# Expert rows in two parts, the last group routed between expert tiles, queries and keys left unfolded

**Profile.** The page is one execution under the profiler, slowest core; times in us unless marked ns, Lnnn a source line. Parts: engine busy times, 40 slices in busy tenths (PEclk is TensorE's granted clock), DMA queues, the critical chain, the costliest instruction groups (busy, mean ns, idle before and its releaser), DMA issues. The chain is left out here.

```text
span 971.4 us, 32438 instructions
## 1 busy us (share of the span) xinstructions
PE 874.3 (90%) x10928; PEld 744.2 (77%) x10928; DVE 738.2 (76%) x2217; ACT 629.0 (65%) x1352; POOL 498.1 (51%) x584
## 2 busy tenths in 40 slices
PE   6899999999999999999999999999856999999800
PEld 5688788888888888888888888888645888888700
DVE  3887678798988979898897988887764666666437
ACT  2678586786777777687677778668503665556525
POOL 3713355363745537364453646534363777777720
PEclk7999999999999999999999999999966999999955
DMA  8100101010110101001010110000013333333259
GB/s 270 55 15 10 36 14 39 5 38 16 33 33 11 38 5 41 27 19 35 8 38 5 44 30 14 25 8 18 13 52 98 104 105 106 106 103 104 74 196 342
DMA packets 55856, 56.69 MB, mean 58 GB/s; under 512 B 7383, under 2 KB 48769, under 8 KB 55809
## 3 DMA queue, kind: packets, MB, share of 16 engines
q1 hardware_dynamic: 46192, 37.01, 12.8%
q0 software_dynamic: 8704, 17.97, 5.1%
q10 hardware_dynamic: 913, 1.15, 0.3%
HBM read 32.76 MB, written 23.36 MB: 58 GB/s over the span
## 5 line engine op out<-in xcount | busy, mean ns | idle before, releaser
L735 ACT ACTIVATE pr<-pr 128x512 f32<-128x512 f32 x128 | 80.8, 631 | 180.7 <-DVE pr L1246 180.7
L856 PE MATMUL bank<-cTh,Ah 128*128 128x256 f32 x584 | 184.9, 317 | 9.3 <-ACT kf L678 4.5
L645 POOL DMA_INDIRECT mixed<-kf,ix_i x144 | 139.6, 970 | 57.4 <-issue 34.1
L678 ACT ACTIVATE kf<-bank 128x512 f32<-128x512 f32 x256 | 154.0, 603 | 4.9 <-PE bank L860 3.6
L860 PE MATMUL bank<-cTh,Al 128*128 128x256 f32 x512 | 145.4, 284 | 0.0
L857 PE MATMUL bank<-cTl,Ah 128*128 128x256 f32 x512 | 145.2, 284 | 0.0
L1256 DVE TENSOR_TENSOR pr<-pr,ri 128x512 f32<-128x512 f32 x128 | 141.8, 1107 | 4.4
L489 POOL TENSOR_TENSOR idle_p<-half 128x1 f32<-128x1 f32 x114 | 40.6, 356 | 194.9 <-DVE slot_ix L1341 168.9
L552 POOL DMA_INDIRECT slots<-zrow,slot_ix x120 | 121.5, 1012 | 33.8 <-issue 23.7
L983 PEld LDWEIGHTS bank<-wo_s,oT 128*128 128x128 f32 x1024 | 124.0, 192 | 8.2 <-ACT oT L731 2.6
L983 PE MATMUL bank<-wo_s,oT 128*128 128x128 f32 x1024 | 124.8, 275 | 2.3 <-ACT oT L731 2.3
(11 more groups left out here) (197 smaller groups left out, 1935.3 us busy)
## 6 DMA issues: line engine op xcount, KB each, us to landing
kf<-slots SPq DMA_DIRECT2D x72, 130.0 KB
xs<-in_x_dram SPq DMA_DIRECT2D x16, 256.0 KB, 3.5
c_in<-in_ctx_dram SPq DMA_DIRECT2D x16, 256.0 KB, 3.0
kf<-mixed SPq DMA_DIRECT2D x8, 512.0 KB, 5.0
vf<-mixed SPq DMA_DIRECT2D x8, 512.0 KB, 5.2
out_dram<-xs SPq DMA_DIRECT2D x16, 256.0 KB, 4.4
mixed<-kf,ix_i POOLq DMA_INDIRECT x144
slots<-zrow,slot_ix POOLq DMA_INDIRECT x120, 2.4
```

The source lines that it names most:

```text
L645: pool.indirect_dma_start(out=mixed, out_offset=bass.IndirectOffsetOnAxis(ap=ix_i[buf][:, j:j + 1], axis=0), in_=y_sb[buf][:, j, :], in_of ...
L678: act.activation(kfs[par][:, 2 * u:2 * u + 2, :], ring[gr.bank(name)].rearrange("p (h t) -> p h t", h=2), ACT.Copy).then_inc(act_ev, 1)
L856: pe.matmul(ps, lh, rh, start=True, stop=False)
```

**Old kernel.**

| | before |
|---|---|
| time, median of three runs (lowest, highest) | 974.08 us (971.72, 974.66) |
| the profiled execution: its own time | 973.17 us |
| the profiled execution: its span | 971.4 us |
| TensorE (PE) busy | 874.3 us, 90% |
| VectorE (DVE) busy | 738.2 us, 76% |
| ScalarE (ACT) busy | 629.0 us, 65% |
| GpSimd (POOL) busy | 498.1 us, 51% |

**Reference program.**

```python
q, k, v = heads(ln(x) @ Wq), heads(ctx @ Wk), heads(ctx @ Wv)
dots = where(mask | causal, -max, q @ k.T * 64 ** -0.5)
x = x + merge(softmax(dots) @ v) @ Wo + bo
z = ln(ln(x)) * ln_g + ln_b           # the residual of the second part is ln(x)
w = top-2 of softmax(z @ rW + rb), divided by their sum
x = x + ln(x) + sum_e w_e * (gelu(z @ W1[e] + b1[e]) @ W2[e] + b2[e])
```

**Patch.**

- `Wq` and `Wk` are no longer folded. They are split into a high and a low part as they are, queries are computed from the normalised rows and keys from the context (the same number of three-pass products as the folded keys took), and a pair's scores become 32 float32 products of 64 x 64 x 64, on the four quadrants of the array. The causal quarter is computed too. The mask is seeded by ScalarE from the byte mask with a scale.
- Expert slots and tables are made in two parts: the first 14 groups (63 tiles), whose table VectorE makes during the last group, and the last two groups (15 tiles). That is 78 tiles in all.
- The tiles of the first part start after the last projection. The last group's normalisation, routing and table are put between tiles 0 to 14 on the engines' own orders, with its eight scatters ahead of those of tile 12.
- The finish of the first groups is put between the last tiles: the adds of groups 0 to 5 after tiles 72 to 77, the others after the last tile. Only the stores and loads from group 10 on wait for all tiles.
- At the start, `x` is loaded first, TensorE runs 23 warming products in place of 11, and the products that fold `b1` move from behind the last routing into the first group.

```diff
...
-    REGION = NTOK + TILE
+    GA = NG - 2
+    REGIONS = (GA * TG + TILE, (NG - GA) * TG + TILE)
+    BASES = (0, E * REGIONS[0] + TILE)
     NB_MAX = NTOK // TILE
-    NT = 2 * NTOK // TILE + E
-    HS = S // 2
-    assert S == 64 and D == P and H == 16 and E == 8 and FC == 2 and NG == 16 and NT % 8 == 0
+    NT_A, NT_B = 2 * GA * TG // TILE + E - 1, 2 * (NG - GA) * TG // TILE + E - 1
+    NT = NT_A + NT_B
+    assert S == 64 and D == P and H == 16 and E == 8 and FC == 2 and NG == 16
 
     x_t = x.rearrange("(n two) s d -> (two s) n d", two=2)
     c_t = ctx_in.rearrange("(n two) s d -> (two s) n d", two=2)
...
+        STRAIGHT = 16
+        ADD_FROM = NT // 8 * 8
...
+            def pad(part_no):
+
+                sp.wait_ge(tab, TAB_NEXT[part_no])
+                for e in range(E):
+                    row = sp.value_load(next_i[part_no][0:1, e:e + 1], min_val=0,
+                                        max_val=BASES[part_no] + REGIONS[part_no] * E - TILE)
+                    sp.dma_start(slots[bass.ds(row, TILE), :].rearrange("(j p) c -> p j c", p=P),
+                                 pad_rows[:, :, :]).then_inc(pad_ok, 16)
+
+            def part_ready(part_no):
+
+                sp.wait_ge(pad_ok, 16 * (2 + E * (part_no + 1)))
+                sp.wait_ge(sent, 32 * GP * (NG if part_no else GA))
+                sp.wait_ge(tab, TAB_ALL[part_no])
 
...
+            def mixed_ready(tiles):
+
+                for buf in range(DEEP):
+                    sp.wait_ge(out_s[buf], 16 * TJ * len(range(buf, tiles, DEEP)))
+
+            pad(0)
+            part_ready(0)
+            sp.wait_ge(sc_ps, 2 * (NP - 2))
             for s in range(DEEP):
                 load_tile(s, s)
...
+            pad(1)
...
+                    next_tile(DEEP * ss + buf, buf)
+            for s in range(NT_A // DEEP * DEEP, NT_A):
+                next_tile(s, s % DEEP)
+            part_ready(1)
+            for s in range(NT_A, NT):
+                next_tile(s, s % DEEP)
+                if s == ADD_FROM - 1:
+                    mixed_ready(NT_A)
+                    for g in range(4):
+                        load_y(g)
+                if s >= ADD_FROM + 3:
+                    store(s - ADD_FROM - 3)
+                    load_y(s - ADD_FROM + 1)
+
+            for g in range(NT - ADD_FROM - 3, GA - 4):
+                store(g)
+                load_y(g + 4)
+            mixed_ready(NT)
+            for g in range(GA - 4, NG):
+                store(g)
+                if g + 4 < NG:
+                    load_y(g + 4)
             sp.wait_ge(stored, 16 * NG)
 
 
...
+                if s == 12:
+                    send(NG - 1, zlast, slot_ix_last)
...
-                act.activation(zT[par][:, :], ps[:, 0:SUB], ACT.Copy).then_inc(act_ev, 1)
-                act.activation(cTh[par][:, :], ps[:, SUB:2 * SUB], ACT.Copy).then_inc(act_ev, 1)
+                act.activation(in_h[par][:, :, :], ps.rearrange("p (w t) -> p w t", w=2), ACT.Copy).then_inc(act_ev, 1)
...
+            def split_qk(w, a, at):
+                act.wait_ge(ld_w[w], 16)
+                act.activation(chunk(Ah, at), (wq_s, wk_s)[w][:, a, :], ACT.Copy,
+                               scale=1.0 if w else DH ** -0.5).then_inc(pro_h, 1)
...
-                rows = masks[hf][:, bass.ds(n, 1), :].to_broadcast([P, 8, S])
-                act.activation(s_ps[hf][:, :].rearrange("p (h s) -> p h s", s=S), rows, ACT.Copy).then_inc(seeded, 1)
+                rows = mask_all[:, hf, bass.ds(n, 1), :].to_broadcast([P, 8, S])
+                act.activation(s_ps[hf][:, :].rearrange("p (h s) -> p h s", s=S), rows, ACT.Copy,
+                               scale=NEG).then_inc(seeded, 1)
...
+            def scale_second(g):
+                buf = g % 4
+                act.wait_ge(yl[buf], 4 * (g - buf) + 16)
+                for t in range(GP):
+                    act.activation(y_in[buf][:, 1, t, :], y_in[buf][:, 1, t, :], ACT.Copy,
+                                   scale=wgt[:, 1, g * GP + t:g * GP + t + 1]).then_inc(ysc, 1)
+
+            def tile_out(s):
                 hi_part(s, s % DEEP)
                 if s >= 3:
                     results(s - 3, (s - 3) % DEEP)
                 if s >= 1:
                     hidden(s - 1, (s - 1) % DEEP)
-            with aligned_loop(mybir.EngineType.Activation, 1, NT // (2 * DEEP)) as ss:
+
+            for s in range(STRAIGHT):
+                tile_out(s)
+                if s == 4:
+                    act.wait_ge(rz_ps, 1)
+                    act.activation(z2T[:, :], bank[6][:, :], ACT.Copy).then_inc(rz_ok, 1)
+                if s == 7:
+                    r_exp(NG - 1)
+            with aligned_loop(mybir.EngineType.Activation, STRAIGHT // (2 * DEEP), NT // (2 * DEEP)) as ss:
                 for k in range(2 * DEEP):
                     hi_part(2 * DEEP * ss + k, k % DEEP)
                     results(2 * DEEP * ss + k - 3, (k - 3) % DEEP)
...
-            def turn(k):
-                w = (wq_s, wk_s)[k // 2]
-                pe.wait_ge(ld_w[k // 2], 16)
-                for j in range(4):
-                    last = pe.transpose(bank[T_BANK[k]][:, j * P:(j + 1) * P], w[:, k % 2, j * P:(j + 1) * P],
-                                        ident[:, :])
-                last.then_inc(pro_t, 1)
-
-            def fold(k):
-                for q in range(4):
-                    for half in range(2):
-                        j = quarter(k).start + q
-                        rows = slice(64 * half, 64 * half + 64)
-                        last = pe.matmul(bank[F_BANK[k + half]][:, q * D:(q + 1) * D], wT[rows, 1, j, :],
-                                         wT[rows, 0, j, :], start=True, stop=True)
-                        if q == 3:
-                            last.then_inc(pro_m, 1)
-
             def warm(times):
...
+            warm(23)
...
             def scores(n, i):
                 par, at = i // 2, P * (i % 2)
-                banks = [s_ps[b][:, :].rearrange("p (j s) -> p j s", s=S) for b in range(2)]
-                if isinstance(n, int) and n == 0:
-                    for b in range(2):
-                        pe.matmul(banks[b], ident_b[:, :], masks[b][:, n, :].unsqueeze(1).to_broadcast([P, 8, S]),
-                                  start=True, stop=False, skip_group_check=True)
-                else:
-                    pe.wait_ge(seeded, 2 * n)
-                keys = kfs[par].rearrange("p (j two) t -> p two j t", two=2)
-
-                def block_product(b, h2, late_q, late_k):
-
-                    place, q, k = 64 * h2 + HS * (late_q ^ b), at + 64 * b + HS * late_q, at + 64 * b + HS * late_k
-                    return pe.matmul(banks[b][place:place + HS, :, HS * late_k:HS * late_k + HS],
-                                     zT[par][:, q:q + HS], keys[:, h2, :, k:k + HS],
-                                     start=False, stop=True, skip_group_check=True)
-
-                for b in range(2):
+                for j in range(H // 2):
                     for h2 in range(2):
-                        for late_q in range(2):
-                            block_product(b, h2, late_q, 0)
-                for h2 in range(2):
-                    for b in range(2):
-                        last = block_product(b, h2, 1, 1)
-                        if h2 == 1:
-                            last.then_inc(sc_ps, 1)
+                        for b in range(2):
+                            dims, place = slice(64 * h2, 64 * h2 + 64), slice(64 * (h2 ^ b), 64 * (h2 ^ b) + 64)
+                            toks = slice(at + 64 * b, at + 64 * b + 64)
+                            last = pe.matmul(s_ps[b][place, S * j:S * j + S], kfs[par][dims, j, toks],
+                                             kfs[par][dims, H // 2 + j, toks], start=False, stop=True,
+                                             skip_group_check=True)
+                            if j == H // 2 - 1 and h2 == 1:
+                                last.then_inc(sc_ps, 1)
...
+            def fold_b1():
+
+                pe.wait_ge(ld_b, 16)
+                for u in range(E * FC):
+                    last = pe.matmul(bank[7][:, u:u + 1], w1_raw[:, u // FC, (u % FC) * P:(u % FC + 1) * P], bc,
+                                     start=True, stop=True)
+                last.then_inc(fold_ps, 1)
...
+            for s in range(2, STRAIGHT):
+                tile_products(s)
+                if s == 4:
+                    pe.wait_ge(shifted, 2 * NP)
+                    pe.wait_ge(zn_ok, GP * NG)
+                    turned_rows(bank[6], zlast).then_inc(rz_ps, 1)
+                if s == 5:
+                    pe.wait_ge(att_ok, NP)
+                    pe.wait_ge(rz_ok, 1)
+                    logits(bank[7]).then_inc(rl_ps, 1)
+                if s == 8:
+                    pe.wait_ge(ch_ok, NG)
+                    ranks(bank[6]).then_inc(rx_ps, 1)
...
+            def table_counts(p):
+
```

(166 more changed lines are left out.)

369 lines of the change are left out of this document (157 added, 212 removed).

**Effect.** The edit cost 0.79% of the run time.

| | before | after |
|---|---|---|
| time, median (lowest, highest), 10 runs each | 972.88 us (971.47, 977.63) | 981.52 us (977.07, 984.12) |
| span of the profiled execution | 971.4 us | 978.4 us |
| TensorE busy | 874.3 us | 885.4 us |
| VectorE busy | 738.2 us | 764.4 us |

The change makes the kernel slower: the ratio of the times is 1.0079, 95% interval 1.0056 to 1.0101.

What follows compares the result with a forecast made beforehand. The prediction took TensorE, busy 541 of 550 us, to bound the loop. Scores -22, finish -22 and start -2, with the stretch around the tiles a draw, sum to -46 us: 928 us, range 906 to 952.

Steps and rivals of the forecast that it cites:

- The step that failed: Loop: TensorE is busy 541 of 550 us, so work taken from it there comes off the end.
- 22 less were forecast: Loop, new scores: 1.16 us a pair instead of 1.50, giving back 22 us over 64 pairs.
- The start: Kernel start: loses the folding, gains the `b1` products in the first group; 2 us less.
- a part of 7 us: VectorE's chains between tiles and the first table in the last group: 7 us added by estimate.
- The gap ahead of the tiles: Between the last projection's end and the first tile: 31 us that now lie under tiles.
- 15 us for six more tiles: Tiles: six more at 2.52 us each, from GpSimd's two scatters a tile every 1.26 us; 15 us added.
- 10 us for the last group's scatters: Tiles: the last group's eight scatters join GpSimd's queue; 10 us added.
- The finish: Last scatter to the end: some 20 us remain of 42, 22 us less.
- The rival that was named: New scores sharing array rows don't overlap: twice 1.16 us a pair, 52 us over the sum, about 980 us; slower overall 0.05.

**Why the prediction was wrong.**

The forecast was 928 us, 46 us less; the kernel takes 981.5 us, 0.8% more than before.

**The step that failed: TensorE is nearly always busy in the loop, "so work taken from it there comes off the end".** It was read from TensorE's 541 busy of 550 us. The work was taken off as sized: the new scores take 1.15 us a pair against 1.50, 0.35 us less where 0.34 us was forecast. But the loop became longer, 42.57 us a steady group (four pairs) against 42.08 and the 40.7 of the forecast. From the first pair's scores to the last pair's it takes 20.7 us more where 22 less were forecast, and that is most of the 53 us by which the forecast missed. The main cause that the runs show is a wait that the change moved. TensorE now asks for both mask seeds of the next scores between the second and third pass of the value product, some 2.5 us of its own work before the scores use them, and ScalarE, which turns out key evictions, probabilities and seeds in a fixed order, isn't there yet in pairs 2 and 3. TensorE waited 15.8 us for seeds, against 1.5 us before the change. With that question alone put late again (at the next input transposes or routing logits, except behind pair 0), the kernel took 963.2 us, ratio to the kernel before 0.9896 (0.9862 to 0.9929). So this one wait, worth 18 us, decides the sign.

**It is not the whole gap.** With the late question a steady group still takes 41.72 us, 1.0 us over the forecast. Pair 0, where the question had stayed early, has 0.3 us of that, and pair 3 has 0.7 us: TensorE waits there for a key eviction at the end of routing logits, about 3 us of small VectorE steps, subtractions and exponentials, as long after the logits (7.0 us) as in the kernel before (6.9 us). That chain doesn't get shorter when TensorE does. When, besides the late question, VectorE's first routing steps were moved behind pair 3's subtractions of the row maxima, the wait moved to the rank products, pair 3 got no shorter and the kernel took 978.0 us. What would free pair 3 stays open.

**The start: two microseconds less were forecast, and the first scores came 0.5 us earlier.** The folding went, and `x` came early enough for the first input transposes at 9.2 us instead of 17.8. But the load of `b2`, which nothing needs there, counts on the semaphore of the vectors, as it did before; the change issues it later (at 9.8 us, not 5.7), behind loads of `W1` and `Wo`, and TensorE stood still for 8.4 us. It then ran at the lower clock (0.58 from 20 to 25 us), but so did the kernel before (0.57). With a semaphore of its own for that load the kernel took 974.3 us, 7 us less; together with the late question 959.4 us. The three groups behind the start lost 8.8 us more. The `b1` products took 5.1 us in the first pair. Seeds held the first group for 2.7 us, against 1.5 us before. Another 3.3 us are one gap of TensorE at the end of the second group, ahead of input transposes, for which the profile names no releaser; its cause stays open:

```profile
119.45 0.43 PE L909 MATMUL bank<-ident,z 128*128 128x128 f32 x2 [3.26 <-issue]
```

**The last group was undersized.** Its pairs lost 6 us where a part of 7 us, for VectorE's chains between tiles and the first table, had been meant to cover this and the tiles. All of it lies between the scores of the last two pairs, 14.8 us against 8.7. VectorE makes the table there between softmax steps, and the longest wait for a seed, 3.6 us, is there. With the question put late that distance is still 13.2 us, so the place of the wait explains little of it. That the table is the cause was only argued.

**The tiles: more waiting for VectorE than for the scatter queue.** The gap ahead of the tiles went as forecast (30 us of 31). Against it the forecast set 15 us for six more tiles and 10 us for the last group's scatters, both read from GpSimd's queue, and a share of the 7 us. The tiles cost 41.5 us more. The price of one more tile was right, though partly by luck: it was 2.52 us from the queue, and in the kernel before it is TensorE that sets 2.48 us, busy without a gap; the two lie close together (length, then busy TensorE, weight loads, VectorE, ScalarE, GpSimd; clock, DMA share, GB/s):

```profile
745.00:905.00 160.00, 160.00 (x1164) 136.05 (x1162) 101.92 (x450) 96.48 (x259) 120.47 (x124) 1.00 0.34 106
```

At 2.48 us, 77 steps from tile to tile are 191 us; they took 217.6. The first 18 steps have 13.5 us of the excess, where the last group's routing and scatters stand between tiles. In the kernel after, the window of these steps reads:

```profile
727.00:785.00 58.00, 46.50 (x321) 38.02 (x320) 41.27 (x192) 29.26 (x72) 39.15 (x41) 0.97 0.35 98
```

Neither TensorE nor GpSimd is full there. The chain that ended last runs for about half of this window over VectorE, its routing and table steps and its low parts of the tiles, and over none of GpSimd's scatters; TensorE waited 8.7 us for the low parts. So the 10 us for scatters stood for the wrong wait, and the part for VectorE's chains was too small; no run changed these steps, so this is read from the profile alone. The 53 steps that follow have 5 us of the excess, and there ScalarE does wait for scatters to land. The last six have 8 us.

**The finish: right in size.** From the last scatter to the end 18.8 us remained, where some 20 us of 42 were forecast. What it cost is in the last six tiles.

That is where the loads of the finish begin. The chain that ended last at that place (start, length, what):

```profile
917.29 0.81 issue
918.10 0.96 POOL mixed L677
...
919.37 5.83 DMA mixed<-kf,ix_i
...
925.92 0.49 ACT pr L824
926.45 1.23 PE bank L1136 x4
```

One scatter landed after 5.83 us, and ScalarE and TensorE stood behind it; the last scatter of the kernel before landed after 2.21 us. It ran beside the first loads of 512 KB from `mixed`. With the late question alone the scatter at this place took 5.50 us, with the semaphore alone 5.21 us, with both 5.17 us. But no run took those loads away, so that they are the reason is only argued.

**The rival that was named did not happen.** The forecast's strongest way to slower was that the new scores, whose successive products share rows of the array, might not overlap, for about 980 us. They overlap just as the products that apply the probabilities do: 59.8 against 60.4 us for the same 3,328 records. The Trainium skill says in general (TensorE: Matmul & The Clock Gate, Packing small matmuls — row/col tiling) that products with small sides can run concurrently in one array, and these times agree with it. That the kernel took 981.5 us, close to that 980, is chance. The price was also added up wrongly: twice 1.16 us a pair is 52 us more than the kernel before spends on scores, and 74 us more than the forecast's sum, so this rival stood for about 1002 us.

**What to carry to other kernels.**

An engine that is 98% busy is bound by its work only as long as each of its waits is answered in time: before counting on work taken from it, write down who answers each wait and how much slack there was, since moving a question 2.5 us ahead took back 18 of the 22 us that shorter products were to save. When a wait moves in a change, look at its new place first: a distance between starts in a steady group shows it in one line. A load that is not needed yet shouldn't count on a semaphore that the first work waits for.

**What the runs showed of the hardware that was not expected.**

TensorE's granted clock, at 1.00 while the warming products ran, was 0.50 between 15 and 20 us, after 8.4 us in which the engine waited. The Trainium skill puts it thus (TensorE: Matmul & The Clock Gate, What's actually happening): "the default state is throttled, and activity releases the throttle." This trace agrees: 0.50 after idling, 0.58 in the first 5 us full of key products, 1.00 from 25 us on. The 23 warming products, which ended 9 us before the key products began, were lost here.

An indirect scatter of 128 rows took 5.83 us to land as the loads of the finish began, against 2.21 us for the last one of the kernel before, when no such loads were under way. That the loads are the reason was not shown.
